# Products of v and of the gates dealt out between halves of two joins on TensorE

### What is the reference?

```python
q = silu(causal_conv(hs @ Wq.T)); k = ...; v = ...      # 4 taps each
beta, gamma, mix = sigmoid(hs @ Wb.T), sigmoid(hs @ Wdec.T), sigmoid(hs @ Wmix.T + mix_bias)
attn = -einsum('bhnik,bhnjk->bhnij', kb, kc)            # chunks of 32, strictly lower
for i in range(1, c):                                   # solves the triangle row by row
    upd = einsum('bhnj,bhnjm->bhnm', attn[..., i, :], attn[..., :, :i])
    attn = attn.at[..., i, :i].add(upd)
attn = attn + eye(c)
ema_out = ema(v, gamma)                                 # s = g * s + (1 - g) * v
```

### Which lines change?

In the loop, four results are projected, the first two taps of the fifth follow, then the lower half of the first join's chunks, two more taps, the upper half, and the four taps of the sixth result. The two gate products stand one after each half of the second join. The waits and signals of each part stay with its first and last piece. The orders of the other engines stay as they are.

```diff
+            def v_taps(s, n, taps):
+
+                if taps[0] == 0:
+                    pe.wait_ge(sem("proj_taken"), NP * s + n - 3)
+                for j in taps:
+                    last = mm(ps[n % 4][:, :], cw[:, 2 * KT + j, :], XNT[:, n % 2, ds(s * 512 + j, 512)],
+                              start=j == 0, stop=j == KT - 1, skip_group_check=True)
+                if taps[-1] == KT - 1:
+                    last.then_inc(sem("proj_done"), 1)
...
-            def join_first(s):
-
-                pe.wait_ge(sem("rq_ready"), 2 * s + 2)
-                pe.wait_ge(sem("d_ready"), s + 1)
-                passed()
-                for m in range(M):
+            def join_first(s, part):
+
+                if part[0] == 0:
+                    pe.wait_ge(sem("rq_ready"), 2 * s + 2)
+                    pe.wait_ge(sem("d_ready"), s + 1)
+                    passed()
+                for m in part:
                     for q in hs:
                         last = mm(ps[4][q, 16 * m:16 * m + 16], AG[q, m, :], TC[q, m, 16:32], start=True, stop=True)
-                last.then_inc(sem("z_done"), 1)
...
+                if part[-1] == M - 1:
+                    last.then_inc(sem("z_done"), 1)
...
             with pe.Fori(0, SG - 1) as i:
-                project(i + 1, False, range(6))
-                join_first(i)
-                project(i + 1, False, range(6, NP))
-                join_second(i)
-                gram(i + 1, False)
+                project(i + 1, False, range(4))
+                v_taps(i + 1, 4, (0, 1))
+                join_first(i, lower_half)
+                v_taps(i + 1, 4, (2, 3))
+                join_first(i, upper_half)
+                v_taps(i + 1, 5, (0, 1))
+                v_taps(i + 1, 5, (2, 3))
+                join_second(i, lower_half)
+                project(i + 1, False, [6])
+                join_second(i, upper_half)
+                project(i + 1, False, [7])
+                gram(i + 1, False, whole)
                 q_sums(i + 1, False)
```

More of the change, by code:

```diff
@@ L659, in _, with gram @@
             hs = [slice(CH * h, CH * h + CH) for h in range(H)]
-            def gram(s, first):
-                for m in range(M):
+            def v_taps(s, n, taps):
[6 more added lines that the diff above has]
+                    last.then_inc(sem("proj_done"), 1)
+            def gram(s, first, part):
+                for m in part:
                     bank, c = ps[6 + m // 8 % 2], 64 * (m % 8)
@@ L684, in q_sums, with join_second @@
                     mm(ps[4 + b][:, :], bdm[:, :, :].rearrange("p h d -> p (h d)"), sqq[:, b, :], start=True, stop=True).then_inc(sem("q_summed"), 1)
-            def join_first(s):
-                pe.wait_ge(sem("rq_ready"), 2 * s + 2)
-                pe.wait_ge(sem("d_ready"), s + 1)
-                passed()
-                for m in range(M):
+            def join_first(s, part):
[3 more added lines that the diff above has]
+                    passed()
+                for m in part:
                     for q in hs:
                         last = mm(ps[4][q, 16 * m:16 * m + 16], AG[q, m, :], TC[q, m, 16:32], start=True, stop=True)
-                last.then_inc(sem("z_done"), 1)
[L696 to L700, removed]
+                if part[-1] == M - 1:
+                    last.then_inc(sem("z_done"), 1)
+            def join_second(s, part):
+                if part[0] == 0:
+                    pe.wait_ge(sem("z_taken"), s + 1)
+                    passed()
+                for m in part:
                     for q in hs:
                         last = mm(ps[5][q, 16 * m:16 * m + 16], Dk[q, m, :], ZS[q, m, :], start=True, stop=True)
-                last.then_inc(sem("joined"), 1)
+                if part[-1] == M - 1:
+                    last.then_inc(sem("joined"), 1)
             s = {n: sem(f"{n}_a") for n in ("xn_ready", "xnT_taken", "xn_turned")}
+            whole, lower_half, upper_half = range(M), range(M // 2), range(M // 2, M)
             for n in range(NG):
@@ L715, in _ @@
             pe.wait_ge(s["xnT_taken"], NG)
-            gram(0, True)
+            gram(0, True, whole)
             q_sums(0, True)
             with pe.Fori(0, SG - 1) as i:
-                project(i + 1, False, range(6))
-                join_first(i)
-                project(i + 1, False, range(6, NP))
-                join_second(i)
-                gram(i + 1, False)
+                project(i + 1, False, range(4))
[10 more added lines that the diff above has]
+                gram(i + 1, False, whole)
                 q_sums(i + 1, False)
-            join_first(SG - 1)
-            join_second(SG - 1)
+            join_first(SG - 1, whole)
+            join_second(SG - 1, whole)
             chain = ((ps[2], ps[3]), (ps[6], ps[7]))
```

### What does the profiler show before the change?

The page is one execution under the profiler, slowest core; times in us unless marked ns, Lnnn a source line. Parts: engine busy times, 40 slices in busy tenths (PEclk is TensorE's granted clock), DMA queues, the critical chain, the costliest instruction groups (busy, mean ns, idle before and its releaser), DMA issues. The chain is left out here.

```text
span 619.3 us, 19408 instructions
## 1 busy us (share of the span) xinstructions
PE 353.5 (57%) x8130; PEld 251.6 (41%) x8130; DVE 310.3 (50%) x925; ACT 149.9 (24%) x263; POOL 229.5 (37%) x277
## 2 busy tenths in 40 slices
PE   0752046506979779789751677777777572017700
PEld 0751034303444354454441456666666471005400
DVE  6696001119569547448458125777676668001105
ACT  1222012202982432422420012222222320003200
POOL 4037717740103241141240523344341007745760
PEclk9999997756999869859985598999899555558855
DMA  9811123232021140040040400000000001131319
GB/s 228 267 35 56 51 86 93 92 115 53 1 74 38 30 120 1 28 121 2 24 124 1 106 4 2 2 0 0 0 0 0 19 0 52 51 102 61 111 51 271
DMA packets 46853, 38.28 MB, mean 62 GB/s; under 512 B 13084, under 2 KB 38192, under 8 KB 46800
## 3 DMA queue, kind: packets, MB, share of 16 engines
q1 hardware_dynamic: 42704, 29.09, 17.1%
q0 software_dynamic: 4096, 8.43, 4.1%
HBM read 22.42 MB, written 15.07 MB: 61 GB/s over the span
## 5 line engine op out<-in xcount | busy, mean ns | idle before, releaser
L652 PE MATMUL bank<-XNT,cw 128*128 (+1 forms) x192 | 85.8, 603 | 3.8 <-issue 3.1
L437 POOL DMA_INDIRECT expert_rows<-XG,VKA x64 | 62.0, 969 | 66.5 <-DVE XG L1169 51.6
L444 POOL DMA_INDIRECT token_rows<-W x64 | 61.3, 958 | 42.5 <-DVE W L1196 23.9
L613 PE MATMUL bank<-ident,W 128*128 128x128 f32 x64 | 13.3, 345 | 79.3 <-DMA W<-expert_rows 79.3
L652 PEld LDWEIGHTS bank<-XNT,cw 128*128 128x128 f32 x192 | 36.3, 193 | 49.8 <-issue 48.7
L574 PE MATMUL bank<-ident,VKA 128*128 128x128 f32 x96 | 23.1, 391 | 50.2 <-DVE VKA L1227 22.6
L613 PEld LDWEIGHTS bank<-ident,W 128*128 128x128 f32 x64 | 9.4, 176 | 92.5 <-DMA W<-expert_rows 63.8
L775 PE MATMUL bank<-W 32*32 32x64 f32 x1024 | 28.1, 221 | 30.0 <-DVE W L1359 30.0
L574 PEld LDWEIGHTS bank<-ident,VKA 128*128 128x128 f32 x96 | 17.5, 214 | 55.3 <-DVE VKA L1227 24.9
L1351 DVE STREAM_TRANSPOSE W<-bank 128x64 f32<-128x64 f32 x64 | 16.0, 250 | 38.2 <-PE bank L775 37.7
L1196 DVE TENSOR_TENSOR W<-bank,VKA 128x512 f32<-128x512 f32 x8 | 5.5, 691 | 58.6 <-PE bank L626 58.6
(11 more groups left out here) (207 smaller groups left out, 811.1 us busy)
## 6 DMA issues: line engine op xcount, KB each, us to landing
W<-expert_rows SPq DMA_DIRECT2D x16, 258.0 KB, 2.8
XG<-token_rows SPq DMA_DIRECT2D x16, 256.0 KB, 4.8
W<-gate_rows SPq DMA_DIRECT2D x32, 128.0 KB, 2.9
MX<-gate_rows SPq DMA_DIRECT2D x64, 64.0 KB, 2.2
expert_rows<-XG SPq DMA_DIRECT2D x8, 258.0 KB, 7.2
X<-in_L_attn_hidden_states SPq DMA_DIRECT2D x4, 512.0 KB, 5.8
token_rows<-W SPq DMA_DIRECT2D x8, 256.0 KB, 5.9
out_x<-X SPq DMA_DIRECT2D x8, 256.0 KB, 3.8
```

Of the source, the lines that this page charges most:

```text
L437: g.indirect_dma_start(slots_d, bass.IndirectOffsetOnAxis(ap=sidx[:, n:n + 1], axis=0), XG[:, n, :], None).then_inc(s["scattered"], 16)
L444: g.indirect_dma_start(back_d, bass.IndirectOffsetOnAxis(ap=XE[e % 4][:, c, D:DI].bitcast(U32), axis=0), EO[e % 4][:, c, :], None).then_in ...
L613: last = tr(ps[e % 2][:, P * c:P * c + P], XE[e % 4][:, c, 0:D], ident[:, :])
L652: last = mm(ps[n % 4][:, :], cw[:, kind * KT + j, :], XNT[:, b, ds(s * 512 + j, 512)], start=j == 0, stop=j == KT - 1)
```

### What were the times without the change?

| | |
|---|---|
| median of three runs | 624.26 us (621.08 to 626.98) |
| the profiled execution | 621.09 us, span 619.3 us |
| TensorE busy | 353.5 us (57%) |
| VectorE busy | 310.3 us (50%) |
| ScalarE busy | 149.9 us (24%) |
| GpSimd busy | 229.5 us (37%) |
| start of the loop's products, three iterations | 184.01, 231.03 and 277.95 us |
| start of the last solve (L1293) | 319.50 us |

### Did it help?

Change in run time: +1.8%.

The changed kernel took 636.75 us, the median of four runs (634.92 to 639.1), against 625.62 us (621.08 to 629.39) for the kernel before on the same chips. The ratio is 1.018 with a 95% interval of 1.010 to 1.026: slower, by about 11 us.

A forecast was written before the change was run, and what follows sets the result against it. Each iteration was taken as bound by TensorE's products racing the chain from v through beta to TT. Changes of +3.3, −0.9 and +1.0 us made +3.4 us, less about 1 us at the loop's return: 626.5 us, range 620 to 633.

The forecast's parts named there:

- a race that ends at the q sums: Each iteration: TensorE's products, about 46.9 us, against the chain from the last v product to table TT, with 3.3 us slack.
- 2.9 us for the first solution: First iteration: TensorE reaches the first half at 199.5, but the solution is ready only at 202.4.
- 2.4 us before the second join: ScalarE takes the first join only after the last v product, so TensorE waits some 2.4 us there.
- the idle stops inside the joins: TensorE stops 2.1 us inside each join; half joins between dense products should hide most of both, about 4 us.
- First step that failed: v is taken 2.4 us later, behind both halves of the first join; in the first iteration 6 us later.
- Second step: Chain to TT: only v's delay moves it, from 270.3 to 272.7, and in the first iteration from 223.77 to 229.8.
- Third step: End of each iteration: the gram should end some 3 us earlier, but the q sums gain only 0.9 us.
- +3.3, −0.9 and +1.0 us: First iteration's q sums later behind TT, then q sums gaining, then the third iteration's last solve later through beta: +3.4 us.
- idle time at the loop's return: Between iterations: about 1 us of it may be overlapped by a later q sum, taken off the total.
- The way to slower that had been named: Stops remain in the halves, v 6 us late every iteration: 10 us, 634 us; slower by over 1% had chance 0.22.

### Why was the prediction wrong?

The forecast was 626.5 us, no change over 1%, with a range up to 633. The kernel took 636.75 us against 625.62, 1.8% slower.

**The main cause.** The q sums, the last products of an iteration, wait for TT, the joined solution scaled by beta, and beta comes back from DRAM only after the gates are stored there. The change puts both things that this store waits for later: the taking of v, behind the halves of the first join, and the last gate product, behind both halves of the second. The store began 32.3 to 32.5 us after an iteration's first product before the change and 38.5 to 40.6 us after it now. Beta, TT and the q sums follow it at a fixed distance (7.0 to 7.4 us from store to q sums), and this chain had only 1.7 to 3.3 us to spare. TensorE now stands still for TT for 3.5, 2.4 and 2.2 us. Each half of the change does it alone: with only v dealt the kernel was 2.2% slower than before, with only the gates dealt 1.8%. Writing TT ahead of the wait for beta took those waits away and shortened the loop by 6.1 of the 13.7 us lost (4.4 if the last solve is counted in); the timed ratio fell only from 1.018 to 1.013, and their intervals overlap. The other 7.7 us lie in TensorE's own stream: in that run it was busy for 119.2 us against 113.4 before the change, and idle for 1.9 us more. So the wait for TT is the largest part of the loss that a run took away, and not the whole of it.

**A link that is order and not data.** v delays the store because VectorE takes the moving average of the span before after it has transposed v of the next span, and SyncE stores the gates after the eight transfers for that span's mix. In the second iteration the average's input was finished by GpSimd at 235.70 and VectorE was done with the solve at 252.11, and the average started at 264.74. No run takes the average ahead of the transpose, or the store ahead of those transfers; how much of the loss either would give back is not shown.

**What held.** The loop was seen rightly as a race that ends at the q sums. TensorE had been said to wait 2.9 us for the first solution (it waited 2.75) and 2.4 us before the second join (2.30), and the idle stops inside the joins to go for the greater part: of 14.0 us in the joins 8.9 went, and 4.7 of the 5.0 us in the gram.

**First step that failed: the size of v's delay.** The forecast said that v would be taken later by 2.4 us, the length of the two halves of the first join, and by 6 us in the first iteration. It measured 4.5 and 4.9 us, and 8.5 in the first. Most of the missing 2.1 to 2.5 us are products at a low clock: the 16 products of q and k took 15.6 us in the second and third iteration, where they take 13.9 at the full clock, and in the first iteration the two products of v behind the wait for the solution and the first half took 3.78 us against 1.9 to 2.0 at the full clock. The windows of the changed kernel (length, busy times, granted clock third from the end):

```profile
203.20:214.20 11.00, 10.91 (x268) 6.07 (x268) 1.02 (x1) 0.60 (x1) 1.75 (x4) 0.69 0.01 3
...
237.50:253.10 15.60, 15.59 (x33) 6.94 (x34) 13.46 (x33) 2.92 (x5) 2.80 (x5) 0.89 0.06 17
```

and of the kernel before, over all the products of its second iteration:

```profile
231.00:251.80 20.80, 20.77 (x48) 9.00 (x48) 13.07 (x31) 4.04 (x6) 2.79 (x5) 1.00 0.03 7
```

1.00 is 2.4 GHz, and 3.78 us is the same work at 1.2 GHz. The Trainium skill, page "TensorE: Matmul & The Clock Gate", section "What's actually happening", says that the gate throttles by how busy TensorE has been lately. The trace agrees in kind: the 0.69 follows an idle stretch of 2.75 us.

**Second step: the gates were left out.** The sum let the store move with v alone. The last gate product ended 9.0 to 10.9 us later than before. In the second and third iteration the store waited for it: ScalarE had taken it at 275.93 in the second and the store started at 275.96, though the eight transfers before it had ended at 275.35. With v late too, the gates added only 0.6 and 1.9 us to the store. With the gates dealt alone the store came 4.8 to 8.6 us later than before, although v in two of three iterations was not late at all.

**Third step: the gram was to end 3 us earlier.** The forecast's own terms, about 4 us of stops hidden less 2.4 us of waiting ahead of the second join, give 1.6. It ended 1.9, 0.6 and 2.8 us later, counted from the first product. The gram itself did shrink, from 9.1 to 5.8 us in the second iteration, but it started later: one stop of 2.4 us stayed in the second join behind its wait for ScalarE, and gate products and pieces ran at the low clock. Removed stops were paid back: 13.6 us of them went, and 8.1 us for TT, 6.9 us for ScalarE's pass and 2.75 us for the solution came. All products of q, k and v together took 69.7 us against 62.5. Gate products and joins took 6.9 us more, gram and q sums 6.0 us less. The lines overlap a little; together TensorE was busier by 7.4 us.

**So the sum.** Forecast for the three iterations: +3.3, −0.9 and +1.0 us, less about 1 us of idle time at the loop's return. That idle time grew from 3.1 to 4.3 us. Measured: +5.6 and +3.0 us between first products and +5.2 us to the last solve. The way to slower that had been named, 634 us, came near the time but not for its reason: it had the stops remain inside the halves and v 6 us late each time, where the halves ran almost without a stop (0.25 us in all) and v was late by 8.5, 4.5 and 4.9 us, for the wait, the halves and the low clock.

**Is the stream of TensorE alone the cause?** No. With ScalarE taking the first join early, its hole vanished and the gram ended 1.6 to 4.2 us earlier than before the change in two iterations, yet the kernel took 643.51 us, and TensorE waited 17.8 us for TT. With TT written first as well it took 634.87 us, still 1.2% slower than before: TensorE then waited 1.46, 4.95 and 3.00 us for the solution, 9.4 us in all, in a loop that was 8.6 us longer than before. This is a cycle that the change itself draws tight: v now stands behind the join, the join behind the solve, the solve behind beta, and beta behind the average that VectorE takes after v. Before, v stood ahead of the join. The gates stood behind it then too, but TensorE reached the join 2.3, 8.0 and 7.8 us after the solution was ready.

Left open: how much of the low clock each hole causes, and why taking the join early made beta land a microsecond later.

### What carries over to other kernels?

Before filling the stops of an engine with other work, ask who waits for that work, and how much slack that chain has: here 19 us of stops looked like room, and the products dealt into them fed a chain with at most 3.3 us to spare. Work with distant consumers (v, the gates) belongs ahead of work with near ones, unless its chain is measured to be loose. When a wait goes and the time stays, look for the next wait in the same iteration, and for a cycle through the loop. Ask of each link in such a cycle whether it carries data or only the order in which an engine was given its work; here one was order alone.

### What did the runs show of the hardware?

- The stops fit a count of instructions. In the second iteration before the change, 41 + 4 + 208 = 253 records, each with its weight load, lie between the stop of 2.13 us in the first join and that of 2.21 us in the second: 506 instructions. The Trainium skill, page "Runtime: NRT & Kernel Launch", section "Instruction fetch mechanics", says that an engine's instructions are fetched in blocks of 256; two blocks fit the 506. That the stops are such fetches is a reading; no run here shows the fetch itself. The page also calls the cost of a crossing mostly hidden. If the stops are crossings, one cost 2.1 us in the first join of small products alone, and at most 0.25 us in its halves with large ones in between, and the measurement decides.
- The return of the loop took back part of what was gained ahead of it. In the two runs with TT written first and no early join, whose q sums never wait, the next product starts 6.3 to 6.5 us after the last piece of the gram starts (280.37 to 286.65, for one), with 3.4 to 3.6 us idle, where the kernels with a wait for TT show 0.5 to 2.3 us. So 1.1 us or more per return was given back there in these runs.
- Idle length alone didn't settle the clock: before the change 2.55 us idle ahead of the second iteration's products was followed by 20.87 us at the full clock, while with the gates dealt alone 1.50 us idle there, with 2.56 us of waiting ahead of the q sums, was followed by 23.93 us for the same 48 records.
